# Second experts: rows scattered to their slots during attention, then loaded and merged, in place of lists and gathers

### Which function is being tuned?

```python
logits = xf @ w_g                                   # 4096 x 8
topv, topi = jax.lax.top_k(logits, 2)
full = full.at[arange(N)[:, None], topi].set(topv)  # the rest is -1e9
probs = softmax(full)
capacity = int(2 * 1.25 * N / 8)                    # 1280 slots for each expert
mask = one_hot(swapaxes(topi, 0, 1), 8)
rank = cumsum(mask.reshape(2 * N, 8)).reshape(2, N, 8) - 1   # all first choices ahead of all second ones
mask = mask * (rank < capacity)
rank_sel = sum(mask * rank, -1); wts = sum(mask * probs[None], -1)
cb[tok, topi[:, k], rank_sel[k]] += wts[k]          # k = 0, 1
exp_batches = einsum('nec,nd->ecd', cb != 0, xf)
h = gelu(einsum('ecd,edh->ech', exp_batches, c_fc)) # 128 -> 512
exp_out = einsum('ech,ehd->ecd', h, c_proj)         # 512 -> 128
out = einsum('nec,ecd->nd', cb, exp_out)
x = layernorm(x + out)
```

### What does the change do?

The lists, their one-hot matmuls and all gathers go. While attention runs, GpSimd scatters each normed row, with its number and its weight in columns 128 and 129, to the slot of its first choice in `first3` and to that of its second choice in `second3` (the second choices fill an expert's slots from the end backwards). Both tensors (10,240 rows of 528 bytes each) are filled by SyncE with blanks (zeros, with the number 1,048,576 in `first3`, which the scatter of results skips) early in the kernel, where the zero fill of `back1` now stands too. In the expert stage SyncE loads the two slot tiles of a turn from each tensor, and VectorE merges them: first + mask * second, the mask being 1 where the slot lies past the count of first choices. Row numbers and weights come out of the merged rows. The ring of result buffers goes from four to five.

```diff
-SCATTERED4 = (("scat4a", 0), ("scat4b", 0), ("scat2a", 16 * TILES0 // 2), ("scat2b", 16 * TILES0 // 2))
+SCATTERED4 = (("scat4a", 0), ("scat4b", 0), ("scat4c", 0), ("scat2a", 16 * TILES0 // 2),
+              ("scat2b", 16 * TILES0 // 2))
+RING4 = len(SCATTERED4)
+TURNS4 = TILES1 // 2
...
+        first3 = nc.dram_tensor("first3", (E * CAP, ROW), F32).ap()
+        second3 = nc.dram_tensor("second3", (E * CAP, ROW), F32).ap()
...
-            sp.dma_start(back1.rearrange("(t p) d -> p t d", p=P),
-                         zeros[:, :].unsqueeze(1).to_broadcast([P, 2 * N // P, D])).then_inc(s["st_zero"], 16)
...
+            for k, dst in enumerate((second3, first3)):
+                sp.dma_start(dst.rearrange("(p n r) c -> p n (r c)", p=P, r=2),
+                             blank[:, k, :, :].rearrange("p r c -> p (r c)").unsqueeze(1)
+                             .to_broadcast([P, E * CAP // (2 * P), 2 * ROW])).then_inc(s["st_fill"], 16)
+            sp.dma_start(back1.rearrange("(p n r) d -> p n (r d)", p=P, r=2),
+                         blank[:, 0, :, :].rearrange("p r c -> p (r c)")[:, 0:2 * D].unsqueeze(1)
+                         .to_broadcast([P, N // P, 2 * D])).then_inc(s["st_zero"], 16)
...
-            x3_v = x3_d.rearrange("(t p) d -> p t d", p=P)
-            with sp.Fori(0, GROUPS) as i:
-                sp.wait_ge(s["keep3"], (i + 1) * GB)
-                sp.dma_start(x3_v[:, ds(i * GT, GT), :], res[:, ds(i * GT, GT), :]).then_inc(s["st_x3"], 16)
-            with sp.Fori(1, E // 2) as i:
-                for u in range(2):
-                    sp.wait_ge(s["down4"], i * (2 * PAIRS) - (1 - u) * PAIRS)
-                    expert_weights(u, i * 2 + u)
+            def rows_in4(n):
+                slot = n % RING4
+                if n >= RING4:
+                    sp.wait_ge(s["rows_t4"], n - RING4 + 1)
+                    sp.wait_ge(s["y4"], (n - RING4 + 1) * 2)
+                    sp.wait_ge(s["back4"], n - RING4 + 1)
+                if n >= 2:
+                    sp.wait_ge(s["merge4"], (n - 1) * 2)
+                for to, src in ((rows4[:, slot], first3), (rows4b[:, n % 2], second3)):
+                    sp.dma_start(to, src[n * 2 * P:(n + 1) * 2 * P, :].rearrange("(p u) c -> p u c", u=2)) \
+                        .then_inc(s["row4" + "abcde"[slot]], 16)
+            sp.wait_ge(s["scat3a"], 256 * GROUPS // 2)
+            sp.wait_ge(s["scat3b"], 256 * GROUPS // 2)
+            for n in range(TURNS4):
+                rows_in4(n)
+                e = (n - 3) // PAIRS
+                if (n - 3) % PAIRS == 0 and 1 <= e < E - 1:
+                    sp.wait_ge(s["down4"], e * PAIRS)
+                    expert_weights((e + 1) % 2, e + 1)
...
-            def file3(i):
+            def total3(i):
...
-                pe.wait_ge(s["hot_lane3"], i + 1)
-                for k in range(2):
-                    if i == GROUPS - 1 and k == 1:
-                        pe.wait_ge(s["filing3_last"], 1)
-                    else:
-                        pe.wait_ge(s["filing3"], i * 2 + k + 1)
-                    for m in range(GT):
-                        ins = nc.tensor.matmul(lists4[k], hot_lane[:, k, m, :],
-                                               filing[:, k, m].rearrange("p a c -> p (a c)"),
-                                               start=False, stop=True, skip_group_check=True)
-                ins.then_inc(s["filed3"], 1)
...
+                      (1, attend), (2, norm2_out), (-1, total3))
+            def pair_transposes(n, a, slot):
+                pe.wait_ge(s["merge4"], (n + 1) * 2)
                 wait(pe, s["x4"], n - 1)
                 for u in range(2):
-                    ins = nc.tensor.transpose(bank[6 + a][:, u * P:(u + 1) * P], got[:, a, u, :], ident[:])
+                    ins = nc.tensor.transpose(bank[6 + a][:, u * P:(u + 1) * P], rows4[:, slot, u, 0:D], ident[:])
...
+                nc.vector.tensor_tensor(pick[:, 0], ranks_of[0], over_tiles(base3[:, 0, :]), ALU.add)
+                nc.vector.scalar_tensor_tensor(out=pick[:, 1], in0=ranks_of[1], scalar=-1.0,
+                                               in1=over_tiles(base3[:, 1, :]), op0=ALU.mult, op1=ALU.add)
+                nc.vector.tensor_scalar(over[:].rearrange("p k t e -> p (k t e)"), bank[3][:, GT * E:3 * GT * E],
+                                        float(CAP), float(FAR), ALU.is_ge, ALU.mult).then_inc(s["slot3"], 1)
...
+                nc.vector.tensor_tensor(flat, flat, over[:].rearrange("p k t e -> p (k t) e"), ALU.add) \
+                    .then_inc(s["over3"], 1)
...
+                if i >= 2:
+                    v.wait_ge(s[("scat3a", "scat3b")[i % 2]], 256)
+                v.wait_ge(s["rt3"], i * 11 + 11)
+                nc.vector.reciprocal(share3[i % 2], diff[:]).then_inc(s["weight3"], 1)
...
-            def match3(i):
-                v.wait_ge(s["column3"], i + 1)
...
-            v.wait_ge(s["filed3"], GROUPS)
...
+            nc.vector.tensor_tensor(mask4[:], slot_no[:], counts[:, 0, :].unsqueeze(2).to_broadcast([P, E, CT]),
+                                    ALU.is_ge).then_inc(s["first4"], 1)
+            v.wait_ge(s["first4"], 2)
+            masks = mask4[:].rearrange("p e c -> p (e c)")
+            def merge4(n, b, slot, k):
+                v.wait_ge(s["row4" + "abcde"[slot]], (k + 1) * 32)
+                for u in range(2):
+                    nc.vector.scalar_tensor_tensor(
+                        out=rows4[:, slot, u, 0:D + 2], in0=rows4b[:, b, u, 0:D + 2],
+                        scalar=masks[:, ds(n * 2 + u, 1)], in1=rows4[:, slot, u, 0:D + 2],
+                        op0=ALU.mult, op1=ALU.add).then_inc(s["merge4"], 1)
+            def turn4(i, p, left):
+                n, k = i * (2 * PAIRS) + p, i * 2 + p // RING4
+                if left >= 2:
+                    merge4(n + 2, p % 2, (p + 2) % RING4, i * 2 + (p + 2) // RING4)
+                name, before = SCATTERED4[p % RING4]
+                wait(v, s[name], before + k * 32)
+                v.wait_ge(s["merge4"], (n + 1) * 2)
                 for u in range(2):
                     v.wait_ge(s[("tile4", "down4")[u]], n + 1)
-                    nc.vector.tensor_scalar(y[:, q, u, :], bank[2 + u][:, 0:D], share[:, ds(n * 2 + u, 1)], None,
-                                            ALU.mult).then_inc(s["y4"], 1)
-            blocks(v, TILES1 // 2, 4, turn4)
+                    nc.vector.tensor_scalar(y[:, p % RING4, u, :], bank[2 + u][:, 0:D],
+                                            rows4[:, p % RING4, u, D + 1:D + 2],
+                                            None, ALU.mult).then_inc(s["y4"], 1)
...
+            for n in range(2):
+                merge4(n, n, n, 0)
+            blocks(v, TURNS4, 2 * PAIRS, turn4)
...
-                        wait(a, s["keep3"], i * GB)
-                        norm_scale(a, tag, b, n, lambda k: rows[:, b, k, :])
+                        if i >= 2:
+                            a.wait_ge(s[("scat3a", "scat3b")[i % 2]], 256)
+                        norm_scale(a, tag, b, n, lambda k: rows3[:, i % 2, b * TB + k, 0:D])
...
+            def back4(n, p, k):
+                name, before = SCATTERED4[p % RING4]
+                a.wait_ge(s["merge4"], (n + 1) * 2)
+                wait(a, s[name], before + k * 32)
+                nc.scalar.copy(back[:, p % RING4, :], rows4[:, p % RING4, :, D:D + 1].rearrange("p u a -> p (u a)")) \
+                    .then_inc(s["back4"], 1)
...
-            def gather(j, a, r, src, tag, transposed):
-                g.wait_ge(s["index" + tag], j + 1)
-                wait(g, s["rows_t" + tag], transposed)
-                apart(g, "passed")
-                for u in range(2):
-                    nc.gpsimd.indirect_dma_start(
-                        out=got[:, a, u, :], out_offset=None, in_=src,
-                        in_offset=bass.IndirectOffsetOnAxis(ap=index[:, r, u:u + 1], axis=0),
-                        bounds_check=src.shape[0] - 1, oob_is_err=False).then_inc(s[f"gath{tag}" + "ab"[a]], 16)
...
+            def scatter3(k, i):
+                done = s[("scat3a", "scat3b")[i % 2]]
+                if k == 0:
+                    if i >= 2:
+                        g.wait_ge(done, 256)
+                    iota(rows3[:, i % 2, :, D:D + 1], [[P, GT]], i * GT * P, 1).then_inc(s["ids3"], 1)
+                    g.wait_ge(s["ids3"], i + 2)
+                    g.wait_ge(s["ln3"], (i + 1) * GB)
+                else:
+                    g.wait_ge(s["keep3"], (i + 1) * GB)
+                g.wait_ge(s["pos3"], i + 1)
+                g.wait_ge(s["weight3"], i * 2 + 1 + k)
+                apart(g, "passed")
+                for m in range(GT):
+                    nc.gpsimd.indirect_dma_start(
+                        out=(first3, second3)[k],
+                        out_offset=bass.IndirectOffsetOnAxis(ap=pos3[:, i % 2, k, m:m + 1], axis=0),
```

(152 more changed lines are left out.)

65 lines of the change are left out of this document (21 added, 44 removed).

### What does the profiler show before the change?

One profiled execution on the slowest core, in us unless ns is written; L12 is line 12 of the kernel. 1 busy time (PEld: TensorE's weight loads), 2 busy tenths in 40 slices (PEclk: granted clock), 3 DMA queues, 4 the chain that ended last, 5 costly groups with the idle time before them and its releaser, 6 DMA issues.

```text
span 770.4 us, 11389 instructions
## 1 busy us (share of the span) xinstructions
PE 570.6 (74%) x3040; PEld 441.7 (57%) x3041; DVE 332.5 (43%) x965; ACT 272.9 (35%) x703; POOL 395.0 (51%) x394
## 2 busy tenths in 40 slices
PE   5999989899672699998467587657877777787700
PEld 2746557476462376666256386645866666676700
DVE  2254594865663244433377879650111111111126
ACT  2433353440011132332457665402333333333306
POOL 3135453845445133435431725325777777777755
PEclk9999999999895699999587877686999999999965
DMA  8950000000242111110300010001211221111166
GB/s 329 333 190 1 1 1 4 25 27 29 109 179 64 48 51 49 52 42 23 109 2 0 28 29 28 27 1 31 68 47 60 65 71 53 60 54 39 39 167 174
DMA packets 49402, 52.17 MB, mean 68 GB/s; under 512 B 6690, under 2 KB 42283, under 8 KB 48338
## 3 DMA queue, kind: packets, MB, share of 16 engines
q1 hardware_dynamic: 41906, 39.12, 16.5%
q0 software_dynamic: 7456, 12.56, 5.1%
HBM read 35.36 MB, written 19.02 MB: 71 GB/s over the span
## 4 chain that ended last, share of the span: by engine, by line
PE 42%; issue 17%; DVE 13%; POOL 11%; DMA 10%; ACT 5%; POOLq 1%; SPq 1%; ACTq 0%; DVEq 0%
DMA got<-x_d,index 7%; PE bank L629 6%; PE bank L494 5%; PE bank L643 5%; POOL back L1575 3%; PE bank L475 3%; PE bank L699 3%; PE bank L763 2%; POOL got L1564 2%; PE bank L578 2%; PE bank L636 2%; POOL x_slots L1509 2%; PE bank L787 2%; DVE acc L832 2%; DVE prod L844 1%
## 5 line engine op out<-in xcount | busy, mean ns | idle before, releaser
L1575 POOL DMA_INDIRECT back<-kspec,back x120 | 119.3, 994 | 98.8 <-DVE kspec L1025 64.9
L1191 DVE TENSOR_SCALAR kspec<-bank,conv 128x128 f32<-128x128 f32 x80 | 28.1, 351 | 186.6 <-PE bank L796 186.6
L1564 POOL DMA_INDIRECT got<-x_d,index x80 | 82.6, 1032 | 42.3 <-ACT index L1408 24.0
L796 PE MATMUL bank<-spec,folded 128*128 128x128 f32 x640 | 84.5, 276 | 0.0
L796 PEld LDWEIGHTS bank<-spec,folded 128*128 128x128 f32 x640 | 81.3, 193 | 2.1
L787 PE MATMUL bank<-km_b,spec 128*128 128x256 f32 x320 | 79.4, 393 | 1.1 <-ACT km_b L1418 1.1
L1424 ACT ACTIVATE folded<-bank 128x512 f32<-128x512 f32 x80 | 47.8, 597 | 58.2 <-PE bank L787 58.2
L494 PE MATMUL bank<-dft,spec 128*128 128x256 f32 x256 | 61.5, 393 | 9.3 <-POOL spec L1480 9.1
L787 PEld LDWEIGHTS bank<-km_b,spec 128*128 128x128 f32 x320 | 59.9, 197 | 8.8 <-issue 0.9
L475 PE MATMUL bank<-eo,dft 128*128 128x512 f32 x128 | 59.3, 608 | 2.8 <-DVE conv L856 2.1
L494 PEld LDWEIGHTS bank<-dft,spec 128*128 128x128 f32 x256 | 49.2, 197 | 19.6 <-POOL spec L1480 10.3
(11 more groups left out here) (209 smaller groups left out, 1055.7 us busy)
## 6 DMA issues: line engine op xcount, KB each, us to landing
back<-zeros SPq DMA_DIRECT2D x1, 4096.0 KB, 16.8
zs<-back SPq DMA_DIRECT2D x6, 512.0 KB, 7.2
gated<-x_slots SPq DMA_DIRECT2D x40, 66.0 KB, 1.8
km_b<-in_kernel_dft SPq DMA_DIRECT2D x3, 768.0 KB, 8.9
res_rows<-in_x SPq DMA_DIRECT2D x1, 2048.0 KB, 22.9
km_b<-in_b SPq DMA_DIRECT2D x1, 2048.0 KB, 14.6
prod<-in_w SPq DMA_DIRECT2D x1, 2048.0 KB, 7.5
dft<-in_w SPq DMA_DIRECT2D x1, 2048.0 KB, 7.7
```

The source lines that it names most:

```text
L796: ins = nc.tensor.matmul(bank[2 + k][:, 0:D], hid1[:, a, c, k * P:(k + 1) * P], proj[:, u, c, :], start=(c == 0), stop=(c == HC - 1))
L1191: nc.vector.tensor_scalar(y[:, q, u, :], bank[2 + u][:, 0:D], share[:, ds(n * 2 + u, 1)], None, ALU.mult).then_inc(s["y4"], 1)
L1564: nc.gpsimd.indirect_dma_start(out=got[:, a, u, :], out_offset=None, in_=src, in_offset=bass.IndirectOffsetOnAxis(ap=index[:, r, u:u + 1], ...
L1575: nc.gpsimd.indirect_dma_start(out=dst, out_offset=bass.IndirectOffsetOnAxis(ap=back[:, q, u:u + 1], axis=0), in_=y[:, buffer, u, :], in_o ...
```

### How fast was the old version?

| what | value |
|---|---|
| median of 3 runs | 773.49 us |
| the profiled execution, its time and its span | 773.01 us, 770.4 us |
| TensorE busy, share of the span | 570.6 us, 74% |
| GpSimd busy, share of the span | 395.0 us, 51% |
| VectorE busy, share of the span | 332.5 us, 43% |
| ScalarE busy, share of the span | 272.9 us, 35% |
| up matmuls of the second experts (L787) | 320 records in 40 turns |
| down matmuls of the second experts (L796) | 640 records in 40 turns |
| transposes of the second experts (L778) | 80 records in 40 turns |
| scatters of both expert stages (L1575) | 120 |
| gathers of the second experts (L1564) | 80 |
| granted TensorE clock, mean over the span | 0.887 |

### What did the forecast say?

GpSimd's gathers and scatters were taken to bound the expert turns, then TensorE. From 773.5 us, 2 us for a later expert start and 2 us for lower-clock matmuls were added, 43 us subtracted: 735 us, range 723 to 750.

### Faster or slower?

The kernel now needs 7.0% less time.

The changed kernel takes 719.57 us (median of 4 runs, 718.64 to 720.07), against 774.09 us for the kernel before (median of 4 runs, 769.69 to 775.80). The ratio is 0.9302, 95% interval 0.9262 to 0.9343: 7% faster. The profiled execution spans 716.9 us against 770.4 us, 53.5 us less.

The account below looks back on a forecast made before the run.

Parts of the forecast that it names:

- GpSimd's issue rate in the expert turns: Expert stage: GpSimd's two gathers and two scatters set the old pace of 5.30 us; without gathers, about 2.6 us of issue.
- Plain loads from SyncE would keep ahead: Expert stage: SyncE's loads of the slot tiles were to run some turns ahead; no size given.
- The turn of 4.15 us: New expert turn, set by TensorE: about 3.94 us busy plus small waits between transposes, gelu and matmuls, estimated at 4.15 us.
- The old turns: Expert turns before the change: some 37 were taken to run at 5.30 us each.
- the 43 us forecast: Expert stage: 37 turns each 1.15 us shorter were to save 43 us.
- The start of the stage: First expert turns: matmuls at TensorE's lower clock stay slow and are not shortened, adding 2 us.
- the last part: After the experts: the 35 us that read back and norm were to stay.
- The attention: GpSimd's scatters bound it from the third group, ending near 520 us; experts start about 2 us later.
- the blank fills: Fills of the slot tensors were to run while the DMA engines are idle; no time was added for them.

### Why the direction was right and the time too high

**The main cause is GpSimd's issue rate in the expert turns, and the prediction had it.** Before the change each turn of two slot tiles had two gathers and two scatters of 128 rows, each 0.97 to 1.05 us of GpSimd and 0.30 us between them, 5.30 us together. With both gathers gone the turn is 3.73 us, TensorE's own time. With two gathers a turn that nothing reads put back into the changed kernel, the turn was 5.29 us and the kernel took 779.14 us, against 719.57 us without and 774.09 us before. With the old lists kept and only the gathers replaced by plain loads, the kernel took 716.26 us. The first of these shows that the issues alone, whoever waits for the data, cost the time; the second that with them gone the whole gain is there, with the lists and the old ring of four result buffers still in place. With one unread gather a turn put back, the kernel took 727.24 us: three issues need 3.94 us a turn, just above TensorE's 3.73 us, and the cost was 7.7 us, far from half of the 59.6 us that two cost. That speaks against shared DMA traffic as the cause.

The Trainium skill, "Perfetto Trace Analysis", section "DMA Instruction — SWDGE (GPSIMD)", says that the profiler ends such an instruction when the last descriptor is generated and not when the data has moved. The trace agrees: the old gathers show a median of 1.02 us each, while their rows landed a median of 2.6 us after the issue. So these bars are engine time and can be added up to a pace, and the landing has to be read elsewhere.

**Plain loads from SyncE would keep ahead: right.** Each of the two loads of 132 KB took SyncE 0.32 to 0.43 us to issue and 2.1 to 2.2 us to land, against a turn of 3.73 us, and no transpose waited for them in the steady turns. The Trainium skill, "DMA: Bandwidth & Descriptors", section "SWDGE vs HWDGE vs iDMA", has GpSimd compute descriptors in software, while dedicated hardware makes those of plain transfers from SyncE and is faster to set up; the trace agrees that the first is the longer: 1.02 us for a gather of 128 rows against 0.32 to 0.43 us for a load of 132 KB.

**The turn of 4.15 us: this is the step that failed.** The prediction took TensorE's busy time for each turn from a window of the kernel before, 3.94 us, and added 0.21 us for small waits. Both parts were too high. The turn is 3.73 us, so on 37 turns the new kernel was forecast 0.42 us x 37 = 15.5 us too slow. Two other terms were off as well, and nearly cancel:

- The old turns were put at 5.30 us for all 37. Only the last 32 went at that pace (the up matmuls from 558.39 to 728.03 us); the five before them took 4.35 us on average, as TensorE ran ahead until GpSimd had fallen behind. Over all 37 the old turn was 5.17 us (536.66 to 728.03 us), the new one 3.74 us (536.72 to 675.14 us). So the turns saved 53.0 us against the 43 us forecast, 10 us more: 15.5 us from the new turn, less 4.8 us from the old one.
- The start of the stage was forecast to cost 2 us for matmuls at the lower clock. It gained 2.3 us instead: the third up group began 3.84 us after the second (532.88 to 536.72 us), before the change 6.16 us (530.50 to 536.66 us). This makes another 4 us. Why the clock returned sooner stays open.

Together with 0.6 us less in the last part and 0.35 us more at the start of the experts, these make up the 15 us between 735 us and 719.57 us. That the 5.30 us error hid part of the turn's error was luck.

The 3.94 us are the stretch from the first transpose of an old turn to the end of its last matmul:

```profile
604.90 0.44 PE L778 MATMUL bank<-ident,got 128*128 128x128 f32 x2 [1.31 <-DMA got<-x_d,index]
605.17 1.06 PE L796 MATMUL bank<-spec,folded 128*128 128x128 f32 x8
606.07 1.89 PE L787 MATMUL bank<-km_b,spec 128*128 128x256 f32 x8
607.79 1.05 PE L796 MATMUL bank<-spec,folded 128*128 128x128 f32 x8
```

The last group ends at 608.84 us. Inside a turn, each group begins 0.15 to 0.18 us before the one ahead of it ends (606.07 against 606.23, 607.79 against 607.96); where the next turn follows at once, that overlap exists between turns as well (in the changed kernel 621.61 against 621.77), and the share counted once a turn drops out. The pair of transposes, too, takes 0.38 us there in place of 0.44. These two make up the 0.21 us between 3.94 and 3.73. As for waits, transpose, copy, gelu and merge all fit under the matmuls. The number could have been read directly: the kernel before ran its third and fourth turns without a wait of TensorE, before GpSimd fell behind. These are its up matmuls of three successive turns:

```profile
536.66 1.89 PE L787 MATMUL bank<-km_b,spec 128*128 128x256 f32 x8
...
540.39 1.89 PE L787 MATMUL bank<-km_b,spec 128*128 128x256 f32 x8
...
544.12 1.89 PE L787 MATMUL bank<-km_b,spec 128*128 128x256 f32 x8
```

The distances are 3.73 us each. The low end of the range, 723 us, amounts to a turn of 3.83 us (4.15 less 12 us / 37), still longer than the real one.

**The attention: right, and the size too.** The prediction said that GpSimd would become the bound from the third group on, that its 32 scatters of the last two groups would end near 520 us, and that the experts would start 2 us later. The last scatter of the changed kernel was issued from 521.20 to 522.17 us, and the experts started 2.35 us later. From 425 us to the last scatter GpSimd had no wait for another engine longer than 0.9 us, while TensorE had finished the last group's router at 496 us and then waited 31 us. What the queue costs was shown by leaving the 32 scatters of the second choices out: 700.41 us, 19 us less, with the first transpose 18.6 us earlier. So the change moves GpSimd's work from a place where it set the pace of 40 turns to one where it sets the start of the stage, and the second is cheaper. Of the 41 us of issue in those 32 scatters 18.6 us set the start of the experts: 8.3 us by which the last group's first scatter comes late, and 10.2 us for its eight second choices. The rest hides behind the attention.

**Two smaller terms.** The last part stayed at 36 to 37 us, as expected, and the blank fills cost nothing that can be seen, also as expected.

### What carries over to other kernels?

For an engine that will become the next bound, read the distance between starts in a stretch where it already runs without waiting, even if that is only three turns; a busy share of a starved stretch counts the end of each burst as work and comes out too long (3.94 us for 3.73 us here). Count, too, how many turns really go at the old pace: here 32 of 40. Count indirect DMAs as engine time of GpSimd, about 1.3 us for each 128 rows in this kernel, and compare their number per turn with the turn of the other engines: the third one cost 8 us in all, the fourth 52 us. A scatter at the producer instead of a gather at the consumer pays as long as the producer stage has room on that engine; what is left in its queue when the stage ends is paid in full. So the next thing to try here, which no run did, would be fewer or earlier scatters for the last group.

### What did the runs show that I had not expected?

**The clock came back at different speeds.** In the kernels with scatters TensorE's second group of up matmuls ran at full clock (2.4 GHz): in the changed kernel it took 1.99 us and began 5.9 us after the first transpose. In the kernel before, the second such group still took 3.78 us at the half clock (1.2 GHz), 5.9 us after its first transpose, and full speed came only with the down matmuls that began 9.5 us after it (1.63 us, the next such group 1.06 us). The timelines, first of the changed kernel, then of the one before:

```profile
528.18 3.75 PE L785 MATMUL bank<-km_b,spec 128*128 128x256 f32 x8 [0.55 <-ACT km_b L1394]
...
532.88 1.99 PE L785 MATMUL bank<-km_b,spec 128*128 128x256 f32 x8 [0.67 <-ACT km_b L1394]
```
```profile
525.80 3.75 PE L787 MATMUL bank<-km_b,spec 128*128 128x256 f32 x8 [0.55 <-ACT km_b L1418]
...
530.50 3.78 PE L787 MATMUL bank<-km_b,spec 128*128 128x256 f32 x8 [0.52 <-ACT km_b L1418]
...
534.08 1.63 PE L796 MATMUL bank<-spec,folded 128*128 128x128 f32 x8
```

TensorE had stood still for 31 us in the first and for 7.7 us in the second, after list matmuls. The kernel with lists and plain loads behaved as the one before (3.78 us), the one with first choices alone as the changed one (1.99 us). Each of these is one traced execution, and the mean granted clock differs between runs of one kernel too (0.859 to 0.869 in the changed one), so whether the difference belongs to the kernels is not shown, nor why it arises. It is worth 2.3 us at the start of the stage here.

**14,656 KB of fills cost nothing visible.** The two fills of 5,280 KB and the one of 4,096 KB took the DMA share between 60 and 120 us from 0.00 to 0.50. TensorE was busy 54.97 us of those 60, at a granted clock of 0.97, against 53.71 us at 1.00 before; at 429 us the two kernels are 0.22 us apart.

**A late queue is invisible until the end.** With one gather a turn put back, every window of the expert stage looks like that of the changed kernel on TensorE, and the cost shows there only behind its last matmul: the last scatter ends 9.6 us later. The sign ahead of it is on GpSimd, whose 38.40 us busy and 39 pauses of 0.30 us fill the 50 us from 600 to 650 us.
